# Bias tables read turned from repeated lines in DRAM, statistics taken batch by batch, gates clipped as columns

## The chip, the cores and the metric

The kernel runs on one core of one Trainium2 chip. The metric is the device time of one launch in microseconds; the runs of the kernel before and of the changed kernel are compared by their medians.

## The reference

A transformer block with adaptive layer norm: 8 batches of 512 tokens, width 128; attention with 16 heads of 64 and a relative-position bias of 32 buckets; then a mixture of 8 experts (the two best by score) of hidden width 352. All in float32.

```python
mod = (silu(c) @ wmod).reshape(8, 6, 1, 128)
sa, ca, ga, sb, cb, gb = (mod[:, i] for i in range(6))
ga = (2 * (ga >= 0) - 1) * maximum(abs(ga), 0.25)          # gb alike
h = layernorm(x) * (1 + ca) + sa
q, k, v = h @ Wq, h @ Wk, h @ Wv                           # 16 heads of 64
bias = transpose(rel_bias[buckets(key - query)], (2, 0, 1))
scores = q @ k.T * 0.25 + bias                             # per head, 512 x 512
x = x + ga * ((softmax(scores) @ v) @ Wo)
h = layernorm(x) * (1 + cb) + sb
score, chosen = top_k(h @ Wg.T, 2)
y = sum(score[e] * ((silu(h @ W1[e].T) * (h @ W2[e].T)) @ W3[e].T) for e in chosen)
x = x + gb * y
```

## The kernel before

The kernel has two parts: attention, batch by batch, which also routes the tokens of the batch before to their experts, and then the experts. A batch of attention is eight slots, one for each pair of heads. In slot p TensorE makes the scores of pair p, the low-precision scores for the row maxima of pair p + 1, the projections of pair p + 2 and the weighted values of pair p - 1, while SyncE places the operands of pair p + 2 by DMA. A bias depends only on key minus query, so a line of 1,023 values holds it for one head; a table with one shifted copy of the line in each partition (`bias_qk` in bf16 for the row maxima, `bias_kq` in float32 for the band of the scores near the diagonal) is what VectorE adds. The DMA that loads a table steps one element forwards in each partition, so the tables are loaded with their partitions in reverse, and TensorE multiplies them by a reversed identity (`flip`); ScalarE and VectorE copy them back. In the set-up the mean and variance of all eight batches are also taken, and the gates are clipped as 128 x 512 tiles.

Of the kernel before, what the change touches and what calls it, by code (L numbers as in the profile page):

```python
# [14 lines left out]
F32 = mybir.dt.float32  # L15
# [42 lines left out]
def shape_constants():  # L58
# [10 lines left out]
    onehot = np.zeros((NBUCKET, n1 + n2 + NT * S), np.float32)  # L69
    onehot[bucket(np.arange(n1) - (S - 1)), np.arange(n1)] = 1  # L70
    onehot[bucket((P - 1) + (SAT - 1) - np.arange(n2)), n1 + np.arange(n2)] = 1
    for kt in range(NT):
        for q in range(S):
            if q < kt * P - (SAT - 1):
                onehot[NBUCKET - 1, n1 + n2 + kt * S + q] = 1
            elif q >= kt * P + P + SAT - 1:
                onehot[NBUCKET // 2 - 1, n1 + n2 + kt * S + q] = 1
    pick = np.zeros((3 * NT, S), np.float32)
    pick[:NT] = -1
    for kt in range(NT):  # L80
# [10 lines left out]
            "onehot": onehot, "pick": pick, "ident": np.eye(P, dtype=np.float32),  # L91
            "flip": np.eye(P, dtype=np.float32)[::-1]}
# [3 lines left out]
NLINE = N1 + N2  # L96

# [17 lines left out]
def build(nc, x, wq, wk, wv, wo, rel_bias, wg, w1, w2, w3, cT, wmod, onehot, pick, ident, flip,  # L115
          route, dest, pads, tri, out):
# [9 lines left out]
    with ExitStack() as whole:  # L126
# [8 lines left out]
        k.stats2 = keep("stats2", [P, NT, 6])  # L135
        k.mv2 = keep("mv2", [P, NT, 2])
        k.root = keep("root", [P, NT])
        k.root_t = keep("root_t", [P, NT])
        k.nmr2 = keep("nmr2", [P, NT])
# [82 lines left out]
        attention(nc, k, x, wq, wk, wv, wo, rel_bias, cT, wmod, onehot, pick, ident, flip, wg, w1, w2, w3, tri, route,  # L222
# [9 lines left out]
def attention(nc, k, x, wq, wk, wv, wo, rel_bias, cT, wmod, onehot, pick, ident, flip, wg, w1, w2, w3, tri, route,  # L232
# [13 lines left out]
    with ExitStack() as ctx:  # L246
# [3 lines left out]
        def sem(name):  # L250
# [20 lines left out]
        mean_var = sb("mean_var", [P, B * NT, 2])  # L271
        rstd = sb("rstd", [P, B * NT])
        nmr = sb("nmr", [P, B * NT])
# [3 lines left out]
        g_ffn = probs[:, 0, 0].rearrange("p t s -> p (t s)")[:, 0:B * D].rearrange("p (b d) -> p b d", d=D)  # L277
        tri_f = probs[:, 0, 1, 0, 0:P]
        x_all = probs[:, 0, 0].rearrange("p t s -> p (t s)").rearrange(
            "p (b d) -> p b d", d=D)  # L280
        x_all2 = probs[:, 0, 1].rearrange("p t s -> p (t s)").rearrange("p (b d) -> p b d", d=D)
        w_raw = probs[:, 1].rearrange("p a t s -> p (a t s)")[:, 0:3 * H * DK]
        onehot_sb = v_sb[0:NBUCKET].rearrange("p t s -> p (t s)")[:, 0:NLINE + NT * S]
        bias_w = h_tmp[0:NBUCKET, 0:H]
        lines = o_sb[0:H].rearrange("p t s -> p (t s)")[:, 0:NLINE + NT * S]
        wmod_sb = probs[:, 1].rearrange("p a t s -> p (a t s)")[:, 3 * H * DK:3 * H * DK + 6 * D]
        c_rep = half_sum[:, :].rearrange("p (b d) -> p b d", d=D)
        far_hi = kab[0:H, 0].rearrange("p a b s -> p (a b s)")
        far_lo = kab[0:H, 1].rearrange("p a b s -> p (a b s)")
        flip_sb = residue[:, 0:P]  # L290
        flip_bf = inv_sum.bitcast(BF16)[:, 0:P]
        stats1 = sums[:, 0:6 * B * NT].rearrange("p (t s) -> p t s", s=6)
        lines_bf = x_out[0:H].rearrange("p t d -> p (t d)").bitcast(BF16)[:, 0:N1]


        in_x = sem("in_x"); in_w = sem("in_w"); in_s = sem("in_s"); in_wo = sem("in_wo")
        in_line = sem("in_line"); in_far = sem("in_far"); in_qk = sem("in_qk"); in_kq = sem("in_kq")
        in_pick = sem("in_pick"); in_flip = sem("in_flip")
        p_pe = sem("p_pe"); p_act = sem("p_act"); p_dve = sem("p_dve"); p_pool = sem("p_pool")

        kq_flip = sem("kq_flip"); kq_done = sem("kq_done")
        qk_flip = sem("qk_flip"); qk_done = sem("qk_done")
        flip_bf_ready = sem("flip_bf_ready"); stats_ready = sem("stats_ready")
        mod_read = sem("mod_read"); gates_read = sem("gates_read")
        cleared = sem("cleared")
        d_chain = sem("d_chain")
# [3 lines left out]


        LINES_BF, FAR_DONE, C_REP = 1, 2, 3

        A_FAR, A_EXP, A_WEIGHT, A_SQRT = 1, 2, 3, 6
        E_MOD, E_GATES = 1, 2

# [67 lines left out]
        with nc.Block() as block:  # L384

            lowered_lines = [(a, min(a + 512, NLINE + NT * S)) for a in range(0, NLINE + NT * S, 512)]
            NL = len(lowered_lines)

            @block.sync
            def _(sp):  # L390
                sp.dma_start(onehot_sb, onehot).then_inc(in_s, 16)
                sp.dma_start(bias_w, rel_bias).then_inc(in_s, 16)
                sp.dma_start(eye[:, :], ident).then_inc(in_s, 16)
                sp.dma_start(flip_sb, flip).then_inc(in_flip, 16)
                sp.dma_start(small[:, 0, :], cT).then_inc(in_s, 16)
                sp.dma_start(wmod_sb, wmod).then_inc(in_s, 16)
                sp.dma_start(x_all, x[0:4].rearrange("b (t p) d -> p (b t) d", p=P)).then_inc(in_x, 16)
                sp.dma_start(x_in[:, :, :], x[0].rearrange("(t p) d -> p t d", p=P)).then_inc(x_landed, 16)
                sp.dma_start(x_all2, x[4:8].rearrange("b (t p) d -> p (b t) d", p=P)).then_inc(in_x, 16)
                for i, w in enumerate((wk, wq, wv)):  # L400
                    sp.dma_start(w_raw[:, i * H * DK:(i + 1) * H * DK], w).then_inc(in_w, 16)
                sp.dma_start(wo_sb[:, :, :], wo.rearrange("(g p) n -> p g n", p=P)).then_inc(in_wo, 16)
                sp.dma_start(picked, pick).then_inc(in_pick, 16)


                sp.wait_ge(p_act, NL)
                sp.dma_start(line_dram, lines[:, 0:NLINE]).then_inc(in_line, 16)
                sp.wait_ge(p_dve, LINES_BF)
                sp.dma_start(line_bf_dram, lines_bf).then_inc(in_line, 16)
                sp.wait_ge(p_dve, FAR_DONE)  # L410
                sp.dma_start(far_dram[:, 0:NT, :], raw(far_hi).rearrange("p (t s) -> p t s", t=NT)).then_inc(in_far, 16)
                sp.dma_start(far_dram[:, NT:, :], raw(far_lo).rearrange("p (t s) -> p t s", t=NT)).then_inc(in_far, 16)
                sp.wait_ge(in_line, 32)
# [4 lines left out]
                sp.wait_ge(in_wo, 16)  # L418

                sp.wait_ge(cleared, 1)  # L420
                sp.wait_ge(in_pick, 16)
                for buf in range(2):
                    for h in range(2):
                        o = DK * (1 - h)
                        sp.dma_start(kab[o:o + 3 * NT, buf, h, 1, :].bitcast(F32),
                                     picked).then_inc(in_pick, 16)
                sp.wait_ge(in_pick, 80)
                sp.wait_ge(in_x, 32)
                sp.wait_ge(stats_ready, 1)
                sp.dma_start(tri_f, tri).then_inc(in_route, 16)  # L430
                sp.dma_start(wg_sb[:, :], wg).then_inc(in_route, 16)
                sp.dma_start(lead_sb[:, :], route[:, 0:2 * NE]).then_inc(in_route, 16)
                sp.dma_start(dest_sb[:, :, :, :], dest.rearrange("p (b t k) -> p b t k", b=B, t=NT)
                             ).then_inc(in_route, 16)

            @block.gpsimd
            def _(pool):
                for s, n in counted:
                    pool.sem_inc(s, n)
                nc.gpsimd.memset(minus_ones[:, :], -1.0).then_inc(p_pool, 1)  # L440
                nc.gpsimd.memset(row_max[:, :, :], 0.0)
                nc.gpsimd.memset(ones[:, :], 1.0)
                nc.gpsimd.memset(taken[:, 0, NT, :], 0.0)
                for i in range(3):
                    nc.gpsimd.memset(small[:, 5 + i, :], EPS if i == 0 else 0.0).then_inc(p_pool, 1)
                nc.gpsimd.memset(qb[:, :, :, :].bitcast(F32), 0.0)
                pool.wait_ge(in_far, 32)
                nc.gpsimd.memset(kab[:, :, :, :, :].bitcast(F32), 0.0).then_inc(cleared, 1)

            chained = [0]  # L450

            def step(ins):

                chained[0] += 1
                ins.then_inc(d_chain, 1)
# [1605 lines left out]
```

## Time and profile before

| | |
|---|---|
| time, median of 3 runs | 1244.13 us (1241.55 to 1244.21) |
| the profiled execution: time, span | 1245.14 us, 1243.3 us |
| TensorE (PE) busy | 1146.6 us, 92% of the span |
| VectorE (DVE) busy | 928.6 us, 75% |
| ScalarE (ACT) busy | 731.2 us, 59% |
| GpSimd (POOL) busy | 739.4 us, 59% |

```profile
## 2 busy tenths in 40 slices
PE   4779999999999999999999999999999996899994
DVE  4566896788678959885888589858985885565667
PEclk9779999999999999999999999999999998899996
DMA  6834464355454445553655364435463572143227
```

Each digit is the busy share of one fortieth of the span (31 us) in tenths; PEclk is the TensorE clock that was granted, in tenths of full speed, and DMA the mean share in which the 16 DMA engines were busy. The set-up is the first two slices and part of the third.

### The profile page before, as it was taken

Reading aid. Unit: us, or ns where it says so; the run is one execution under the profiler, and the core shown is the slowest. Engines: PE = TensorE matmul, PEld = TensorE weight load, DVE = VectorE, ACT = ScalarE, POOL = GpSimd, SP = SyncE. Lnnn points to the kernel's source line nnn. Section 1 sums busy time; section 2 is a strip of 40 time slices with the busy share of each in tenths; the row PEclk is TensorE's granted clock in tenths of the full one; section 3 lists DMA queues with packets and bytes.
Section 4 is the critical chain, followed back from the end, with each engine's and each line's share of the span. In section 5 each row is a group of like instructions: output and inputs, shape, how many; then the busy total and the mean of one; then the engine's idle time right before and its main releaser. Section 6 shows DMA issues by size and latency. Waiting matters only on the chain. (4 is left out here: it accounts for less than half of the span.)

```text
span 1243.3 us, 20205 instructions
## 1 busy us (share of the span) xinstructions
PE 1146.6 (92%) x5632; PEld 650.1 (52%) x5632; DVE 928.6 (75%) x2543; ACT 731.2 (59%) x1210; POOL 739.4 (59%) x594
## 2 busy tenths in 40 slices
PE   4779999999999999999999999999999996899994
PEld 1345444544554464446444644464446443899993
DVE  4566896788678959885888589858985885565667
ACT  4526767566656656665766576756665663444441
POOL 0104765567766767675867586857685774364442
PEclk9779999999999999999999999999999998899996
DMA  6834464355454445553655364435463572143227
GB/s 189 256 79 105 110 146 117 93 129 117 115 125 115 112 108 128 126 129 78 149 134 117 73 164 115 116 96 136 113 147 94 117 203 75 53 130 79 63 66 222
DMA packets 110662, 150.34 MB, mean 121 GB/s; under 512 B 16605, under 2 KB 54766, under 8 KB 110474
## 3 DMA queue, kind: packets, MB, share of 16 engines
q1 hardware_dynamic: 102010, 138.03, 45.5%
q0 software_dynamic: 4320, 8.92, 2.1%
q10 hardware_dynamic: 4224, 2.10, 0.6%
q8 instruction: 50, 0.82, 0.3%
q14 instruction: 58, 0.48, 0.1%
HBM read 34.46 MB, written 14.82 MB: 40 GB/s over the span
## 5 line engine op out<-in xcount | busy, mean ns | idle before, releaser
L675 POOL TENSOR_TENSOR half_sum<-probs 128x1024 f32<-128x1024 f32 x126 | 299.1, 2374 | 204.4 <-ACT probs L829 196.7
L1004 DVE CUSTOM_DVE_ANT_0 ps<-ps,bias_qk 128x512 f32<-128x512 f32 x512 | 344.6, 715 | 69.2 <-PE ps L1314 65.4
L829 ACT ACTIVATE probs<-ps 128x1024 f32<-128x1024 f32 x256 | 257.3, 1022 | 51.1 <-DVE ps L1015 50.7
L1396 PE MATMUL ps<-probs,v_sb 128*64 128x512 f32 x1024 | 261.4, 611 | 0.0
L1015 DVE TENSOR_TENSOR ps<-ps,bias_kq 128x218 f32<-128x218 f32 (+1 forms) x512 | 198.3, 439 | 73.8 <-PE ps L1379 73.5
L680 POOL TENSOR_TENSOR key_sum<-half_sum 128x512 f32<-128x512 f32 x126 | 183.1, 1453 | 51.5 <-PE ps L1416 42.1
L1367 PE MATMUL ps<-qa,kab 128*128 128x512 f32 x512 | 169.8, 433 | 23.3 <-ACT probs L829 18.8
L1379 PE MATMUL ps<-qb,kab 128*128 128x512 f32 x512 | 154.0, 402 | 0.0
L1314 PEld LDWEIGHTS ps<-k_bf,q_bf 64*128 64x128 bf16 x512 | 24.5, 93 | 184.1 <-DVE row_max L1004 118.9
L1655 POOL DMA_INDIRECT y_dram<-y_sb,rows x71 | 68.6, 966 | 84.8 <-ACT y_sb L1676 82.1
L662 POOL TENSOR_TENSOR residue<-sums,inv_sum 128x512 f32<-128x512 f32 x63 | 80.4, 1277 | 60.3 <-ACT inv_sum L845 60.3
L1367 PEld LDWEIGHTS ps<-qa,kab 128*128 128x128 f32 x512 | 82.2, 190 | 61.1 <-ACT probs L829 40.3
L851 ACT ACTIVATE qb<-ps 4x512 fp32r<-4x512 f32 x128 | 75.5, 590 | 64.6 <-PE ps L1300 61.9
L835 ACT ACTIVATE sums<-ps 128x512 f32<-128x512 f32 x63 | 37.7, 598 | 124.5 <-PE ps L1416 124.4
L1379 PEld LDWEIGHTS ps<-qb,kab 128*128 128x128 f32 x512 | 93.7, 189 | 32.2 <-issue 13.1
L1396 PEld LDWEIGHTS ps<-probs,v_sb 128*64 128x64 f32 x1024 | 56.7, 135 | 97.3 <-issue 97.3
L1314 PE MATMUL ps<-k_bf,q_bf 64*128 64x512 bf16 x512 | 100.5, 389 | 6.2 <-DVE row_max L1004 6.2
L1004 DVE DVE_READ_ACCUMULATOR2_ANT row_max<- 128x1 f32 x512 | 72.7, 142 | 0.0
L807 ACT ACTIVATE q_hi<-ps 128x512 fp32r<-128x512 f32 x64 | 38.2, 597 | 58.1 <-PE ps L1291 58.1
L1416 PE MATMUL ps<-key_sum,minus_ones 128*64 128x512 f32 x252 | 68.0, 616 | 2.6 <-ACT score L871 2.6
L1676 ACT ACTIVATE y_sb<-ps,rows 128x128 f32<-128x128 f32 x71 | 26.1, 368 | 74.9 <-PE ps L1966 74.9
L743 POOL DMA_INDIRECT rows_dram<-ext,slot_at x56 | 58.0, 1036 | 17.2 <-issue 11.0
(249 smaller groups left out, 1936.6 us busy)
## 6 DMA issues: line engine op xcount, KB each, us to landing
kab<-k_hi SPq DMA_DIRECT2D x128, 256.0 KB
qa<-q_hi SPq DMA_DIRECT2D x256, 128.0 KB
kab<-k_lo SPq DMA_DIRECT2D x128, 128.0 KB
qb<-q_lo SPq DMA_DIRECT2D x128, 128.0 KB
rows<-rows_dram SPq DMA_DIRECT2D x71, 65.0 KB, 1.9
x_in<-x SPq DMA_DIRECT2D x16, 256.0 KB, 3.3
y_in<-y_dram SPq DMA_DIRECT2D x8, 512.0 KB, 6.8
bias_qk<-line_bf_dram SPq DMA_DIRECT2D x1, 3584.0 KB, 14.5
```

Of the source, the lines that this page charges most:

```text
L662: nc.gpsimd.tensor_tensor(residue[:, :], sums[:, :], inv_sum[:, :], ALU.mult).then_inc(residue_ready, 1)
L675: nc.gpsimd.tensor_tensor(half_sum[:, :], pr[:, 0:2, :].rearrange("p t s -> p (t s)"), pr[:, 2:4, :].rearrange("p t s -> p (t s)"), ALU.ad ...
L680: nc.gpsimd.tensor_tensor(key_sum[:, h, :], half_sum[:, 0:S], half_sum[:, S:], ALU.add).then_inc(keys_summed, 1)
L829: nc.scalar.activation(probs[:, p % 2, h, kt:kt + 2, :], ST[:, kt:kt + 2, :], ACT.Exp).then_inc(p_ready, 1)
L851: nc.scalar.activation(qb[o:o + NT, p % 2, h, :], MX[o:o + NT, 0, :], ACT.Copy).then_inc(m_placed, 1)
L1004: nc.vector.tensor_tensor_reduce(out=MX[:, i % 2, :], in0=MX[:, i % 2, :], in1=bias_qk[:, (2 * p + h) % H, off:off + S], scale=1.0, scalar ...
L1015: ins = nc.vector.tensor_tensor(ST[:, kt, lo:hi], ST[:, kt, lo:hi], bias_kq[:, 2 * p + h, off:off + hi - lo], ALU.add)
L1314: nc.tensor.matmul(MX[:, h, :], q_bf[rows(h), p % 2, t * P:(t + 1) * P], k_bf[rows(h), p % 2, :], start=True, stop=True).then_inc(mx_mm, 1)
L1367: nc.tensor.matmul(ST[:, kt, :], kab[:, p % 2, h, 0, kt * P:(kt + 1) * P], qa[:, p % 2, h, :], start=True, stop=False)
L1379: ins = nc.tensor.matmul(ST[:, kt, :], kab[:, p % 2, h, 1, kt * P:(kt + 1) * P], qb[:, p % 2, h, :], start=False, stop=True)
L1396: ins = nc.tensor.matmul(PV[rows(h), :], v_sb[:, kt, n * DK:(n + 1) * DK], probs[:, p % 2, h, kt, :], start=kt == 0, stop=kt == NT - 1)
L1655: nc.gpsimd.indirect_dma_start(y_dram, bass.IndirectOffsetOnAxis(y_rows[:, i % RING, D + 1:D + 2].bitcast(U32), 0), y_sb[:, i % RING, :], ...
```

## The change

The lines are written to DRAM 23 times each (`COPIES`), one copy after another, and the tables are read from there with two partition steps, one line less 16 elements and one line less 1 element, so that each partition starts one element further back: they land in order and are not reversed on TensorE. They are read pair by pair (`tables`), the later pairs between the placements of the first batch's slots, and `row_maxima` of the first batch waits for its pair's. The rows for the far parts of the bias are made by one matmul of a block matrix. The mean and variance of a batch's tokens are no longer taken for all batches in the set-up: `aggregate`, in slot 2 of the batch before, takes them together with those of the routed tokens, and `roots` and `refine_root` handle both. The gates are clipped as 128 x 16 columns, multiplied into an identity by GpSimd, and spread over the partitions by four matmuls with a matrix of ones in the first slot. The set-up's loads are issued from two queues, SyncE's and ScalarE's.

```diff
+TURN = 16
+COPIES = P // TURN + TURN - 1
...
-    line_dram = nc.dram_tensor("line_dram", [H, NLINE], F32, kind="Internal").ap()
-    line_bf_dram = nc.dram_tensor("line_bf_dram", [H, N1], BF16, kind="Internal").ap()
+    line_dram = nc.dram_tensor("line_dram", [H, COPIES, N2], F32, kind="Internal").ap()
+    line_bf_dram = nc.dram_tensor("line_bf_dram", [H, COPIES, N1], BF16, kind="Internal").ap()
...
-                src = bass.AP(line_bf_dram.tensor, 0, [[1, P], [N1, H], [1, T1W]])
-                sp.dma_start(bias_qk[:, :, :], src).then_inc(in_qk, 16)
-                src = bass.AP(line_dram.tensor, N1, [[1, P], [NLINE, H], [1, BANDW]])
-                sp.dma_start(bias_kq[:, :, :], src).then_inc(in_kq, 16)
...
-                dve.wait_ge(in_x, 32)
-                for t in range(B * NT):
-                    src = x_all[:, t, :] if t < 16 else x_all2[:, t - 16, :]
-                    ins = nc.vector.bn_stats(stats1[:, t, :], src)
-                step(ins)
-                for t in range(B * NT):
-                    ins = nc.vector.bn_aggr(mean_var[:, t, :], stats1[:, t, :])
-                ins.then_inc(stats_ready, 1)
...
+                def tables(p):
+
+                    for h in (2 * p, 2 * p + 1):
+                        src = bass.AP(line_bf_dram.tensor, h * COPIES * N1 + P - 1,
+                                      [[N1 - TURN, P // TURN], [N1 - 1, TURN], [1, T1W]])
+                        sp.dma_start(bias_qk[:, h, :], src).then_inc(in_table[p], 16)
+                        src = bass.AP(line_dram.tensor, h * COPIES * N2 + P - 1,
+                                      [[N2 - TURN, P // TURN], [N2 - 1, TURN], [1, BANDW]])
+                        sp.dma_start(bias_kq[:, h, :], src).then_inc(in_table[p], 16)
+
+                sp.dma_start(x_in[:, :, :], x[0].rearrange("(t p) d -> p t d", p=P)).then_inc(x_landed, 16)
+                sp.dma_start(onehot_sb, onehot).then_inc(in_s, 16)
+                sp.dma_start(bias_w, rel_bias).then_inc(in_s, 16)
+                for i, w in enumerate((wk, wq)):
+                    sp.dma_start(w_raw[:, i * H * DK:(i + 1) * H * DK], w).then_inc(in_w, 16)
+                sp.dma_start(picked, pick).then_inc(in_pick, 16)
+
+                for j, some in enumerate((slice(0, 4), slice(4, H))):
+                    heads = len(range(H)[some])
+                    sp.wait_ge(line_bf_ready, 1)
+                    sp.dma_start(line_bf_dram[some], lines_bf[some].unsqueeze(1).to_broadcast([heads, COPIES, N1])
+                                 ).then_inc(in_line[j], 16)
+                    sp.wait_ge(line_ready, 1)
+                    sp.dma_start(line_dram[some], lines[some].unsqueeze(1).to_broadcast([heads, COPIES, N2])
+                                 ).then_inc(in_line[j], 16)
+                sp.wait_ge(far_hi_ready, 1)
+                sp.wait_ge(far_lo_ready, 1)
+                for kt in range(NT):
+                    sp.dma_start(far_dram[:, kt::NT, :], o_sb[kt * H:(kt + 1) * H, 1:3, :]).then_inc(far_stored, 16)
+                sp.wait_ge(in_line[0], 32)
+                tables(0)
+                tables(1)
+                sp.wait_ge(set_up, KAB_ZERO)
+                sp.wait_ge(qb_cleared, 1)
+                sp.wait_ge(in_pick, 16)
+                for buf in range(2):
+                    for h in range(2):
+                        o = DK * (1 - h)
+                        sp.dma_start(kab[o:o + 3 * NT, buf, h, 1, :].bitcast(F32),
+                                     picked).then_inc(in_pick, 16)
                 place_pair(0, 0)
+                sp.wait_ge(in_line[1], 32)
+                tables(2)
                 load_x(1)
                 place_pair(0, 1)
-                sp.wait_ge(gates_read, 1)
-                sp.dma_start(gate_dram, g_ffn).then_inc(gate_stored, 16)
+                tables(3)
                 for p in FIRST:
                     slot(0, p)
+                    tables(p + 4)
+                sp.wait_ge(gate_copied, 4)
+                sp.dma_start(gate_dram, g_ffn.rearrange("p (b d) -> p b d", d=D)).then_inc(gate_stored, 16)
...
                 for b in range(B - 1):
                     for nb, p in ROUND:
                         slot(b + nb, p)
+                        if (b, nb) == (0, 0) and p + 4 < NP:
+                            tables(p + 4)
                         if (nb, p) == (1, 1):
...
+                pool.wait_ge(gate_ready, 1)
+                pool.wait_ge(in_eye, 16)
+                for r in range(4):
+                    for i in range(4):
+                        ins = nc.gpsimd.tensor_scalar(gate_rhs[:, r, i * D:(i + 1) * D], eye[:, :],
+                                                      gate_small[:, 3, r // 2, 4 * (r % 2) + i:4 * (r % 2) + i + 1],
+                                                      None, ALU.mult)
+                    ins.then_inc(rhs_ready, 1)
...
                 def roots(r):
 
-                    act.wait_ge(r_aggr, r + 1)
-                    act.wait_ge(r_norm, r)
-                    nc.scalar.activation(root_t[:, :], mv2[:, :, 1], ACT.Ln, bias=small[:, 5, 0:1]).then_inc(r_log, 1)
-                    act.wait_ge(r_log, r + 1)
-                    nc.scalar.activation(root[:, :], root_t[:, :], ACT.Exp, scale=-0.5).then_inc(r_root, 1)
+                    n, of = r + 2, both(r)
+                    act.wait_ge(r_aggr, n + 1)
+                    if r >= 0:
+                        act.wait_ge(r_norm, r)
+                    nc.scalar.activation(root_t[:, of, :], mv2[:, of, :, 1], ACT.Ln, bias=small[:, 5, 0:1]
+                                         ).then_inc(r_log, 1)
+                    act.wait_ge(r_log, n + 1)
+                    nc.scalar.activation(root[:, of, :], root_t[:, of, :], ACT.Exp, scale=-0.5).then_inc(r_root, 1)
...
+                def gates(r):
+
+                    act.wait_ge(gate_mm, r + 1)
+                    dst = (g_attn.rearrange("p b d -> p (b d)") if r < 2 else g_ffn)[:, r % 2 * S:(r % 2 + 1) * S]
+                    nc.scalar.activation(dst, PV, ACT.Copy).then_inc(gate_copied, 1)
+
...
                 def normalise(b):
 
-                    dve.wait_ge(x_landed, at(b, 16, 16))
+                    dve.wait_ge(r_refined, b + 1)
                     dve.wait_ge(xt_done, at(b, 1, 0))
                     if b >= 2:
                         dve.wait_ge(r_xt, b - 1)
                     for t in range(NT):
-                        at_t = bass.ds(b * NT + t, 1)
-                        ins = nc.vector.tensor_scalar(xn[:, t, :], x_in[:, t, :], rstd[:, at_t],
-                                                      nmr[:, at_t], ALU.mult, ALU.add)
+                        ins = nc.vector.tensor_scalar(xn[:, t, :], x_in[:, t, :], root[:, 1, t:t + 1],
+                                                      nmr2[:, 1, t:t + 1], ALU.mult, ALU.add)
                     ins.then_inc(xn_ready, 1)
...
                             dve.wait_ge(max_t_mm, at(b, NP, p))
+                            if b == 0 and p < NP:
+                                dve.wait_ge(in_table[p], 64)
...
                 def aggregate(r):
-                    dve.wait_ge(r_stats, r + 1)
-                    dve.wait_ge(r_norm, r)
-                    for t in range(NT):
-                        ins = nc.vector.bn_aggr(mv2[:, t, :], stats2[:, t, :])
+                    n = r + 2
+                    if n < B:
+                        dve.wait_ge(x_landed, at(n, 16, 16))
+                        for t in range(NT):
+                            ins = nc.vector.bn_stats(stats2[:, 1, t, :], x_in[:, t, :])
+                        step(ins)
+                    if r >= 0:
+                        dve.wait_ge(r_stats, r + 1)
+                        dve.wait_ge(r_norm, r)
+                    for i in range(2)[both(r)]:
+                        for t in range(NT):
+                            ins = nc.vector.bn_aggr(mv2[:, i, t, :], stats2[:, i, t, :])
                     ins.then_inc(r_aggr, 1)
...
-                    if p == 2 and b >= 1:
+                    if p == 2:
                         aggregate(b - 1)
-                    if p == 3 and b >= 1:
+                    if p == 3:
                         refine_root(b - 1)
...
+                raw_g = modT[:, 2::3, :]
+                step(nc.vector.tensor_scalar(gate_small[:, 0], raw_g, -1.0, None, ALU.mult))
+                step(nc.vector.scalar_tensor_tensor(out=gate_small[:, 1], in0=gate_small[:, 0], scalar=0.25, in1=raw_g,
+                                                    op0=ALU.max, op1=ALU.max))
+                step(nc.vector.tensor_scalar(gate_small[:, 2], raw_g, 0.0, 2.0, ALU.is_ge, ALU.mult))
+                nc.vector.scalar_tensor_tensor(out=gate_small[:, 3], in0=gate_small[:, 2], scalar=-1.0,
+                                               in1=gate_small[:, 1], op0=ALU.add, op1=ALU.mult).then_inc(gate_ready, 1)
...
-                for j, g in enumerate((g_attn, g_ffn)):
-                    for half in range(2):
-                        raw_g = ps[:, 2 * j + half, :].rearrange("p (b d) -> p b d", d=D)
-                        dst = g[:, 4 * half:4 * half + 4, :]
-                        tmp = xn[:, :, :]
-                        step(nc.vector.tensor_scalar(tmp, raw_g, -1.0, None, ALU.mult))
-                        step(nc.vector.scalar_tensor_tensor(out=dst, in0=tmp, scalar=0.25, in1=raw_g,
-                                                            op0=ALU.max, op1=ALU.max))
-                        step(nc.vector.tensor_scalar(tmp, raw_g, 0.0, 2.0, ALU.is_ge, ALU.mult))
-                        step(nc.vector.scalar_tensor_tensor(out=dst, in0=tmp, scalar=-1.0, in1=dst,
-                                                            op0=ALU.add, op1=ALU.mult))
...
+                def gates(r):
+
+                    pe.wait_ge(rhs_ready, r + 1)
+                    pe.wait_ge(gate_copied, r) if r else pe.wait_ge(far_lo_ready, 1)
+                    nc.tensor.matmul(PV, ones_f[:, :], gate_rhs[:, r, :], start=True, stop=True).then_inc(gate_mm, 1)
...
+                pe.wait_ge(in_s, 32)
+                for i, (a, e) in enumerate(((0, S), (S, N1), (N1, NLINE))):
+                    nc.tensor.matmul(ps[0:H, i, 0:e - a], bias_w, onehot_sb[:, a:e],
+                                     start=True, stop=True).then_inc(early_mm, 1)
+                pe.wait_ge(c_ready, 1)
+                pe.wait_ge(in_c, 32)
+                for j in range(6):
+                    ins = nc.tensor.matmul(ps[:, 3, j * B:(j + 1) * B], wmod_sb[:, j * D:(j + 1) * D],
+                                           small[:, 4, :], start=True, stop=True)
+                ins.then_inc(early_mm, 1)
+                pe.wait_ge(in_far, 80)
+                nc.tensor.matmul(PV[0:NT * H], far_w, far_map, start=True, stop=True).then_inc(early_mm, 1)
+                pe.wait_ge(in_eye, 16)
                 transpose_tokens(0)
                 pe.wait_ge(h_tmp_ready, at(0, 1, 1))
+                pe.wait_ge(wr_lo, 1)
                 project_keys(0, 0)
+                pe.wait_ge(wr_lo, 2)
                 project_queries(0, 0)
 
-                pe.wait_ge(flip_bf_ready, 1)
-                pe.wait_ge(in_qk, 16)
-                pe.wait_ge(mod_read, 1)
-                for n in range(2 * H):
-                    if n >= 2:
-                        pe.wait_ge(qk_done, n - 1)
-                    half = n % 2 * (T1W // 2)
-                    nc.tensor.matmul(ps[:, 4 + n % 2, 0:T1W // 2], flip_bf,
-                                     bias_qk[:, n // 2, half:half + T1W // 2],
-                                     start=True, stop=True).then_inc(qk_flip, 1)
-                pe.wait_ge(in_kq, 16)
-                pe.wait_ge(gates_read, 1)
-                for h in range(H):
-                    if h >= 4:
-                        pe.wait_ge(kq_done, h - 3)
-                    nc.tensor.matmul(ps[:, h % 4, 0:BANDW], flip_sb, bias_kq[:, h, :],
-                                     start=True, stop=True).then_inc(kq_flip, 1)
-                pe.wait_ge(qk_done, 2 * H)
                 maxima_scores(0, 0, (0, 1, 2, 3))
                 project_keys(0, 1)
                 maxima_scores(0, 0, (4, 5))
                 project_queries(0, 1)
                 maxima_scores(0, 0, (6, 7))
+                pe.wait_ge(in_pick, 80)
+                pe.wait_ge(in_wo, 16)
+                pe.wait_ge(set_up, ALL_SET)
```

## Rows read from the trace of the kernel before

**Rows 1.** Timeline of the set-up: start us, length us, engine, line, operation, count [idle before].

```profile
40.97 0.47 PE L1289 MATMUL ps<-h_hi,wqk_h 128*128 128x512 f32 x1 [2.38 <-DVE h_lo L977]
...
44.56 0.97 PE L1494 MATMUL ps<-bias_qk,inv_sum 128*128 128x448 bf16 x2
...
64.36 10.01 PE L1502 MATMUL ps<-bias_kq,residue 128*128 128x308 f32 x32
...
74.30 0.39 PE L1314 MATMUL ps<-k_bf,q_bf 64*128 64x512 bf16 x2
```

**Rows 2.** Timeline of slot 2 of the second batch.

```profile
238.02 0.37 DVE L1058 BATCH_NORM_AGGREGATE mv<-stats 128x2 f32<-128x6 f32 x4
...
240.00 0.52 SPq L589 DMA_DIRECT2D x_in<-x  x1
...
240.35 1.08 PE L1416 MATMUL ps<-key_sum,minus_ones 128*64 128x512 f32 x4
```

**Rows 3.** The loads of x on line 589: from issue to landing.

```profile
DMA to landing us min/median/max: 2.9/3.4/3.7
```

More of the change, by code:

```diff
@@ L134, in build @@
         k.modT = keep("modT", [P, 6, B])
[L135 to L139, printed above, removed]
+        k.stats2 = keep("stats2", [P, 2, NT, 6])
+        k.mv2 = keep("mv2", [P, 2, NT, 2])
+        k.root = keep("root", [P, 2, NT])
+        k.root_t = keep("root_t", [P, 2, NT])
+        k.nmr2 = keep("nmr2", [P, 2, NT])
         k.score = keep("score", [P, NT, NE])
@@ L303, in attention @@
-        flip_bf_ready = sem("flip_bf_ready"); stats_ready = sem("stats_ready")
-        mod_read = sem("mod_read"); gates_read = sem("gates_read")
-        cleared = sem("cleared")
+        lines = o_sb[0:H, 0, 0:N2]
+        lines_bf = x_out[0:H].rearrange("p t d -> p (t d)").bitcast(BF16)[:, 0:N1]
+        far_hi = o_sb[0:NT * H, 1, :]
+        far_lo = o_sb[0:NT * H, 2, :]
+        tri_f = o_sb[:, 3, 0:P]
+        gate_rhs = o_sb[:, 4:8, :]
+        g_ffn = ext.rearrange("p t k r -> p (t k r)")[:, 0:B * D]
@@ new lines, in attention @@
+        in_s = sem("in_s"); in_c = sem("in_c"); in_eye = sem("in_eye"); in_far = sem("in_far")
+        in_w = sem("in_w"); in_wv = sem("in_wv"); in_wo = sem("in_wo"); in_pick = sem("in_pick")
+        in_line = [sem(f"in_line_{j}") for j in range(2)]
+        in_table = [sem(f"in_table_{p}") for p in range(NP)]
+        set_up = sem("set_up"); qb_cleared = sem("qb_cleared")
+        early_mm = sem("early_mm"); line_ready = sem("line_ready"); line_bf_ready = sem("line_bf_ready")
+        c_exp = sem("c_exp"); c_ready = sem("c_ready"); gate_ready = sem("gate_ready")
@@ L436, in _ @@
[L436 to L448, printed above, removed]
@@ L516, in _ @@
-            @block.tensor
-            def _(pe):
-                pe.wait_ge(in_s, 80)
-                for i, (a, e) in enumerate(lowered_lines):
-                    if i >= 8:
-                        pe.wait_ge(p_act, i - 7)
-                    nc.tensor.matmul(ps[0:H, i % 8, 0:e - a], bias_w, onehot_sb[:, a:e],
-                                     start=True, stop=True).then_inc(p_pe, 1)
-                pe.wait_ge(p_dve, C_REP)
-                pe.wait_ge(p_act, NL)
-                for j in range(6):
-                    ins = nc.tensor.matmul(ps[:, 4, j * B:(j + 1) * B], wmod_sb[:, j * D:(j + 1) * D],
-                                           small[:, 4, :], start=True, stop=True)
-                ins.then_inc(p_pe, 1)
-                for j in range(2):
-                    gate = wmod_sb[:, (2 + 3 * j) * D:(3 + 3 * j) * D]
-                    for b in range(B):
-                        rep = c_rep[:, b, :]
-                        ins = nc.tensor.matmul(ps[:, 2 * j + b // 4, (b % 4) * D:(b % 4 + 1) * D],
-                                               rep, gate, start=True, stop=True)
-                ins.then_inc(p_pe, 1)
@@ L657, in _ @@
             def _(pool):
+                nc.gpsimd.memset(far_w, 0.0).then_inc(set_up, 1)
+                nc.gpsimd.memset(small[:, 5, :], EPS).then_inc(set_up, 1)
+                for s, n in counted:
+                    pool.sem_inc(s, n)
+                nc.gpsimd.memset(row_max[:, :, :], 0.0).then_inc(set_up, 1)
+                nc.gpsimd.memset(kab[:, :, :, :, :].bitcast(F32), 0.0).then_inc(set_up, 1)
+                nc.gpsimd.memset(minus_ones[:, :], -1.0).then_inc(set_up, 1)
+                nc.gpsimd.memset(ones[:, :], 1.0).then_inc(set_up, 1)
+                nc.gpsimd.memset(ones_f[:, :], 1.0).then_inc(set_up, 1)
+                nc.gpsimd.memset(taken[:, 0, NT, :], 0.0).then_inc(set_up, 1)
+                pool.wait_ge(gate_ready, 1)
[6 more added lines that the diff above has]
+                    ins.then_inc(rhs_ready, 1)
+                pool.wait_ge(in_pick, 80)
                 def inverse_residue(b, p):
@@ new lines, in _ @@
+                nc.scalar.dma_start(wmod_sb, wmod).then_inc(in_c, 16)
+                nc.scalar.dma_start(eye[:, :], ident).then_inc(in_eye, 16)
+                nc.scalar.dma_start(far_map, far).then_inc(in_far, 16)
+                act.wait_ge(set_up, FAR_ZERO)
+                for kt in range(NT):
+                    nc.scalar.dma_start(far_w[kt * NBUCKET:(kt + 1) * NBUCKET, kt * H:(kt + 1) * H], rel_bias
+                                        ).then_inc(in_far, 16)
+                nc.scalar.dma_start(w_raw[:, 2 * H * DK:3 * H * DK], wv).then_inc(in_wv, 16)
@@ new lines, in _ @@
+                nc.scalar.dma_start(wo_sb[:, :, :], wo.rearrange("(g p) n -> p g n", p=P)).then_inc(in_wo, 16)
+                act.wait_ge(early_mm, LINE_BF_MM)
+                nc.scalar.activation(lines_bf, ps[0:H, 0:2, :].rearrange("p a s -> p (a s)")[:, 0:N1], ACT.Copy
+                                     ).then_inc(line_bf_ready, 1)
+                act.wait_ge(set_up, EPS_SET)
+                roots(-2)
+                act.wait_ge(in_w, 32)
+                high_part(0, wqk_h[:, 0, :])
@@ L1162, in slot @@
                         low_tokens(b + 1)
-                    if p == 2 and b >= 1:
+                    if p == 2:
                         aggregate(b - 1)
-                    if p == 3 and b >= 1:
+                    if p == 3:
                         refine_root(b - 1)
@@ new lines, in _ @@
+                step(nc.vector.tensor_scalar_add(small[:, 2, :], small[:, 1, :], 1.0))
+                step(nc.vector.reciprocal(small[:, 3, :], small[:, 2, :]))
+                nc.vector.tensor_tensor(small[:, 4, :], small[:, 3, :], small[:, 0, :], ALU.mult).then_inc(c_ready, 1)
+                dve.wait_ge(early_mm, LINES_MM)
+                nc.vector.tensor_copy(lines, ps[0:H, 2, 0:N2]).then_inc(line_ready, 1)
+                refine_root(-2)
+                normalise(0)
+                dve.wait_ge(early_mm, MOD_MM)
@@ L1202, in _ @@
+                for j in range(6):
+                    src = ps[:, 3, j * B:(j + 1) * B]
+                    if j in (1, 4):
+                        ins = nc.vector.tensor_scalar_add(modT[:, j, :], src, 1.0)
+                    else:
+                        ins = nc.vector.tensor_copy(modT[:, j, :], src)
+                step(ins)
                 modulate(0)
+                low_part(0, wqk_l[:, 0, :], wqk_h[:, 0, :])
                 low_tokens(0)
+                low_part(1, wqk_l[:, 1, :], wqk_h[:, 1, :])
```

303 lines of the change are left out of this document (117 added, 186 removed).

## The prediction

> Two stretches decide this change: the set-up, and slot 2 of every batch from the second on.
>
> Set-up. TensorE begins the first key projection at 40.97 us, the 32 reversals of the query-side table at 44.56, those of the key-side table at 64.36, and only at 74.30 the first maxima scores, behind which the steady slots follow [rows 1]. The reversals go: 74.3 - 44.6 = 29.7 us straight off the path. The statistics of all eight batches, four of the seven one-hot matmuls and the wide gate clipping leave the stretch ahead of or beside it, so the projection itself should start about 10 us earlier. The copies of the lines must still be written and four heads of table read, by DMA, before the first maxima. I put these at about 35 us: 39 us gained. Four gate matmuls and the per-pair table loads then share the first slots; that is cheap.
>
> Steady state. The statistics of the next batch's tokens now sit on VectorE in front of the aggregation in slot 2, and wait for x. The aggregation stands at 238.02, but SyncE issues the load of x only at 240.00, after eight placements and the store of x1 [rows 2], and it lands 3.4 us later [rows 3]: VectorE would stand still for 243.4 - 238.0 = 5.4 us. TensorE has the denominators until 241.43 [rows 2] and then needs row maxima that VectorE has not made; it resumes near 246. That is about 4.5 us per batch in a stretch where TensorE is over 95% busy, so not recovered. It falls on six batches (the first has its x early, the last loads none): 27 us given back.
>
> Sum: 1244 - 39 + 27 = 1232 us. The strongest way to the other side: the tables arrive late, so that only 30 us are gained, and each stall grows to 6.5 us because TensorE's clock falls after it: 1244 - 30 + 39 = 1253 us.
>
> I predict 1231 us, range 1212 to 1246; faster by over 0.2% 0.80, within 0.2% 0.09, slower by over 0.2% 0.11.

## The result

The changed kernel is slower.

| | median | range | ratio to the kernel before |
|---|---|---|---|
| before | 1244.17 us (4 runs) | 1241.55 to 1244.58 | |
| changed | 1275.22 us (4 runs) | 1272.38 to 1276.06 | 1.025, 95% interval 1.0229 to 1.0271 |

The profiled execution of the changed kernel took 1272.38 us, its span is 1270.3 us. These are the lines of its page that answer to those shown of before, busy tenths in 40 slices:

```profile
PE   4189999899979997999899979998999998599994
DVE  4159885788578856885788568857885887485667
PEclk9999999899989998999899989998999999799997
DMA  7667753455445444553565346535552753143227
```

The set-up is shorter, but in its second slice TensorE is busy one tenth of the time. And the clock line has something new: during attention it dips in every fourth slice, six times in all, where before it was level. (The 9s at its very start say nothing: this trace has no record of the clock before 72.0 us, and the page prints full clock where there is none.)

To see where the time went, take from both traces the moment at which TensorE begins to transpose the row maxima, which is the start of a slot (worked out from the traces):

| | before | changed | changed minus before |
|---|---|---|---|
| start of batch 0, slot 0 | 83.4 us | 66.1 us | -17.3 |
| slot 2 of batches 1 to 6, each | 12.8 us | 20.0, 21.4, 22.0, 20.1, 21.7, 20.0 us | +48.5 in all |
| every other slot up to there, in all | | | -0.4 |
| start of batch 7, slot 7 | 1021.8 us | 1052.5 us | +30.7 |

So the set-up gave 17.3 us, and one slot of each of six batches took back 48.5 us. The sum, +30.7 us, is close to the difference of the medians (1275.22 - 1244.17 = 31.05). The two profiled executions differ by less, 27.0 us (spans 1270.3 and 1243.3): behind the start of batch 7, slot 7, that of the changed kernel was 3.7 us shorter (217.8 against 221.5 us). The change leaves that part, mostly the experts, nearly as it was, and over the seven traces of this case it took 217.2 to 221.5 us.

This is slot 2 of the second batch (batch 1) in the changed kernel: start us, length us, engine, line, operation [idle before, released by]. It answers to [rows 2] and [rows 3].

```profile
219.39 0.78 DVE L964 TENSOR_TENSOR ps<-ps,bias_kq 128x218 f32<-128x218 f32 x2 [0.44 <-PE ps L1362]
...
222.40 1.08 PE L1401 MATMUL ps<-key_sum,minus_ones 128*64 128x512 f32 x4
222.44 0.49 SPq L413 DMA_DIRECT2D x_in<-x  x1
225.61 0.87 DVE L1008 BATCH_NORM_STATS2 stats<-x_in 128x6 f32<-128x128 f32 x4 [5.44 <-DMA x_in<-x]
226.51 0.64 DVE L1015 BATCH_NORM_AGGREGATE mv<-stats 128x2 f32<-128x6 f32 x8
227.07 0.75 DVE L964 TENSOR_TENSOR ps<-ps,bias_kq 128x308 f32<-128x308 f32 x2
...
229.18 0.61 PE L1297 MATMUL ps<-k_bf,q_bf 64*128 64x512 bf16 x2 [5.70 <-DVE row_max L953]
```

VectorE ends the first band of the slot at 220.17 and stands still for 5.44 us until x lands; then it has 1.5 us of statistics and aggregation before the second band. TensorE runs out of work when the denominators are done, at 223.48, and idles for 5.70 us. Over the six batches VectorE's standstill was 5.3 to 6.3 us and TensorE's idle time 5.6 to 6.6 us. Busy time of each engine in the stretches around that idle time (us, PE, PEld, DVE, ACT, POOL, granted clock, DMA share, GB/s) shows what comes after:

```profile
219.00:225.60 6.60, 4.36 (x18) 1.50 (x16) 0.78 (x2) 1.66 (x3) 0.38 (x1) 1.00 0.75 181
225.60:229.20 3.60, 0.02 (x2) 0.03 (x2) 3.56 (x19) 1.32 (x3) 0.25 (x1) 0.51 0.01 2
229.20:232.60 3.40, 3.40 (x9) 2.23 (x9) 2.76 (x8) 2.14 (x4) 3.32 (x2) 0.52 0.00 0
```

The granted clock falls from 1.00 to 0.50 while TensorE is idle, and is still there in the first 3.3 us of its work after it (the trace has the low level from 225.6 to 232.5 us). Two matmuls of the key projection begin 0.43 us apart there (231.59 and 232.02), against 0.23 us in the kernel before at 1.00 (242.71 and 242.94). In the kernel before, the same stretch of slot 2 and 400 us of attention looked like this, with TensorE at 98 and 97%:

```profile
237.00:243.60 6.60, 6.46 (x29) 2.88 (x27) 5.61 (x20) 4.98 (x9) 3.66 (x3) 1.00 0.73 178
200.00:600.00 400.00, 388.38 (x1836) 199.80 (x1835) 312.66 (x865) 257.17 (x390) 269.75 (x207) 1.00 0.49 115
```

The waits of VectorE (engine and line, waited for: us in total, times, longest us) in the changed kernel:

```profile
DVE stats L1008 <- DMA x_in<-x: 35.9, 7, 6.3
DVE ps L953 <- DMA bias_kq<-line_dram: 22.9, 1, 22.9
```

The first line is the six standstills and the wait for the first load of the kernel (1.05 us). The second is the set-up: the row maxima of the first pair wait 22.9 us for their tables. The timeline of the set-up shows why the tables were late:

```profile
12.49 4.11 SPq L453 DMA_DIRECT2D line_bf_dram<-x_out  x1
...
16.64 3.95 SPq L456 DMA_DIRECT2D line_dram<-o_sb  x1
...
21.20 17.05 SPq L461 DMA_DIRECT2D far_dram<-o_sb  x4
...
25.61 0.61 PE L1297 MATMUL ps<-k_bf,q_bf 64*128 64x512 bf16 x2 [1.35 <-ACT q_bf L712]
38.29 2.51 SPq L438 DMA_DIRECT2D bias_qk<-line_bf_dram  x1
...
48.56 0.70 DVE L953 CUSTOM_DVE_ANT_0 ps<-ps,bias_qk 128x512 f32<-128x512 f32 x1 [22.95 <-DMA bias_kq<-line_dram]
...
60.25 0.60 ACT L697 ACTIVATE k_hi<-ps 128x512 fp32r<-128x512 f32 x1 [33.75 <-DMA qb<-q_lo]
```

TensorE makes its first maxima scores at 25.61 us, against 74.30 before [rows 1]. But SyncE spends 17.05 us on issuing four small stores behind the repeated lines, so the first table load is issued at 38.29 and the first row maxima are taken at 48.56. Later, the high parts of the keys of pair 1, whose projection is done at 52.2, wait until 60.25 for the last placement of pair 0: ScalarE writes them into the buffer (`k_hi`) that the placements of pair 0 read, and waits for all of those.

### The profile page after: what moved, and what is told of

Read it like the earlier page. It is cut to its first block and busy times, and to the rows that moved or that the text cites. A ratio compares the mean times of both kernels' runs of the same rounds, so it can differ in the third digit from the quotient of the medians.

```text
span 1270.3 us, 20008 instructions
## 1 busy us (share of the span) xinstructions
PE 1121.3 (88%) x5538; PEld 635.5 (50%) x5538; DVE 913.1 (72%) x2510; ACT 712.2 (56%) x1177; POOL 745.7 (59%) x609
## 5 line engine op out<-in xcount | busy, mean ns | idle before, releaser
L1350 PE MATMUL ps<-qa,kab 128*128 128x512 f32 x512 | 172.4, 439 | 21.5 <-ACT probs L720 17.2
L1362 PEld LDWEIGHTS ps<-qb,kab 128*128 128x128 f32 x512 | 95.1, 192 | 32.7 <-issue 12.1
L1272 PE MATMUL ps<-h_hi,wqk_h 128*128 128x512 f32 x128 | 60.6, 474 | 13.2 <-DVE k_lo L931 10.4
```

The costliest lines, as they stand in the source:

```text
L1350: nc.tensor.matmul(ST[:, kt, :], kab[:, p % 2, h, 0, kt * P:(kt + 1) * P], qa[:, p % 2, h, :], start=True, stop=False)
L1362: ins = nc.tensor.matmul(ST[:, kt, :], kab[:, p % 2, h, 1, kt * P:(kt + 1) * P], qb[:, p % 2, h, :], start=False, stop=True)
```

## Experiments

### x loaded ahead of the placements

The changed kernel with one move in SyncE's order: the load of x, with the store of x1 that stands in front of it, goes ahead of slot 1's placements.

```diff
                     for nb, p in ROUND:
-                        slot(b + nb, p)
-                        if (b, nb) == (0, 0) and p + 4 < NP:
-                            tables(p + 4)
                         if (nb, p) == (1, 1):
                             store_x1(b)
                             if b + 2 < B:
                                 load_x(b + 2)
                             else:
                                 load_residual(B - 1)
-                        elif (nb, p) == (0, 4):
+                        slot(b + nb, p)
+                        if (b, nb) == (0, 0) and p + 4 < NP:
+                            tables(p + 4)
+                        if (nb, p) == (0, 4):
```

> The changed kernel with one move: in the round of slot 1, SyncE stores x1 and issues the load of the next batch's x ahead of the placements of pair 3 instead of behind them. VectorE still takes the statistics batch by batch, in the same place. Theory A (VectorE stands still for x, and all that follows from that standstill is the loss): slot 2 of batches 1 to 6 falls from 20.0-22.0 us to within a few tenths of the 12.8 us that it took before, the granted clock no longer falls to 0.5 once per batch, and the time falls by about 6 x 8.1 = 48 us less the 1.5 us of statistics and aggregation that stay on VectorE in each batch: 1228 to 1238 us, below the kernel before. Theory B (the statistics themselves, the wider root operations or the table loads crowd the slots): slot 2 stays above 15 us and the time stays above 1255 us.

Measured: 1225.84 us (1223.89 to 1228.12), ratio to the kernel before 0.986 (0.9837 to 0.9883). Slot 2 of batches 1 to 6 took 13.0 us each. In its timeline x is issued at 208.60, and the statistics follow the first band with no wait:

```profile
208.60 0.44 SPq L413 DMA_DIRECT2D x_in<-x  x1
...
217.62 0.78 DVE L964 TENSOR_TENSOR ps<-ps,bias_kq 128x218 f32<-128x218 f32 x2 [0.42 <-PE ps L1362]
218.31 0.86 DVE L1008 BATCH_NORM_STATS2 stats<-x_in 128x6 f32<-128x128 f32 x4
219.20 0.64 DVE L1015 BATCH_NORM_AGGREGATE mv<-stats 128x2 f32<-128x6 f32 x8
219.76 0.75 DVE L964 TENSOR_TENSOR ps<-ps,bias_kq 128x308 f32<-128x308 f32 x2
```

Theory A holds and B falls: the place in the queue is worth 1275.2 - 1225.8 = 49 us. The time is a little under the range I gave, because the 1.5 us of statistics that stay on VectorE cost only 0.2 us per batch when there is no standstill with them.

### The wait alone, in the kernel before

The aggregation in slot 2 waits for x to land; no statistics move.

```diff
                 def aggregate(r):
+                    if r + 2 < B:
+                        dve.wait_ge(x_landed, at(r + 2, 16, 16))
                     dve.wait_ge(r_stats, r + 1)
```

> The kernel before, set-up and all, with one wait added: the aggregation in slot 2 waits for the next batch's x to land (nothing reads it there). No statistics move. Theory A: slot 2 of batches 1 to 6 grows from 12.8 to about 19-21 us, the clock falls after each, and the kernel takes 1283 to 1292 us. Theory B: a wait of about 5 us is made up within the batch (VectorE is busy only 75%), and the kernel stays under 1260 us.

Measured: 1281.21 us in one run, beside a median of 1242.94 us for the kernel before, run along with it. Slot 2 took 18.3, 18.9, 19.0, 18.8, 19.1 and 18.9 us. The wait, and what it stops:

```profile
240.53 0.52 SPq L589 DMA_DIRECT2D x_in<-x  x1
...
243.69 0.38 DVE L1060 BATCH_NORM_AGGREGATE mv<-stats 128x2 f32<-128x6 f32 x4 [5.04 <-DMA x_in<-x]
...
246.10 0.61 PE L1316 MATMUL ps<-k_bf,q_bf 64*128 64x512 bf16 x2 [4.13 <-DVE row_max L1004]
```

A wait that no data needs, put into the kernel before, costs 38 us. Slot 2 is at the low end of what I expected or a little below it (19 to 21), and the total just under the range: without the statistics behind the wait, TensorE idles 4.1 us here instead of 5.7, and in each of the six batches the clock was down for 3.4 us, against 6.8 to 10.2 us in the changed kernel (from the clock's records in the traces).

### x loaded ahead of the last two placements

```diff
-                def place_pair(b, p):
+                def place_pair(b, p, between=None):
...
+                    if between:
+                        between()
                     sp.wait_ge(q_lo_ready, at(b, NP, p + 1))
...
-                def slot(b, p):
-                    place_pair(b, p + 2)
+                def slot(b, p, between=None):
+                    place_pair(b, p + 2, between)
...
-                        slot(b + nb, p)
+                        slot(b + nb, p, (lambda: load_x(b + 2)) if (nb, p) == (1, 1) and b + 2 < B else None)
...
                             store_x1(b)
-                            if b + 2 < B:
-                                load_x(b + 2)
-                            else:
+                            if b + 2 >= B:
                                 load_residual(B - 1)
```

> The changed kernel with the load of the next x issued ahead of the last two placements of pair 3 and of the x1 store, about 2 us earlier than in the changed kernel: VectorE's standstill should shrink from 5.4 to about 3.4 us. If the loss goes one to one with the standstill and the clock still falls after it, slot 2 takes 18 to 20 us and the kernel about 1263 us. If a shorter standstill leaves the clock up, slot 2 takes about 16.5 us and the kernel about 1250 us.

Measured: 1260.61 us in one run. Slot 2 took 18.8, 18.8, 19.5, 18.0, 19.0 and 19.1 us.

```profile
219.41 0.40 SPq L415 DMA_DIRECT2D x_in<-x  x1
...
222.74 0.87 DVE L1008 BATCH_NORM_STATS2 stats<-x_in 128x6 f32<-128x128 f32 x4 [3.42 <-DMA x_in<-x]
```

The first case: 2.0 us less standstill (in the batch shown; 2.3 on average) gives 2.0 us less per batch (48.5 - 36.5 = 12 us over six batches), and the clock still fell each time (3.4 to 6.8 us long). So a standstill of 3.4 us is not short enough to be free. But the standstill is not the whole loss, as the three kernels side by side show (sums over slot 2 of the six batches, us, worked out from the traces):

| | VectorE's standstill | TensorE idle | granted clock at 0.50 while TensorE works again | growth of slot 2 |
|---|---|---|---|---|
| changed | 34.9 | 36.4 | 26.3 | 48.5 |
| the wait alone, in the kernel before | 32.5 | 27.1 | 20.1 | 36.4 |
| x ahead of the last two placements | 21.3 | 22.9 | 29.9 | 36.5 |

The idle time and half of the work time at the lower level add up to 49.5, 37.1 and 37.8 us, within 1.3 us of the growth. The last two kernels lose the same, though TensorE idles 4.2 us less in the last: there the clock stayed down longer.

### Lines of four heads only

On top of the first experiment. The lines of heads 4 to 15 are not stored; their tables are read from the lines of heads 0 to 3.

```diff
-                        src = bass.AP(line_bf_dram.tensor, h * COPIES * N1 + P - 1,
+                        src = bass.AP(line_bf_dram.tensor, h % 4 * COPIES * N1 + P - 1,
...
-                        src = bass.AP(line_dram.tensor, h * COPIES * N2 + P - 1,
+                        src = bass.AP(line_dram.tensor, h % 4 * COPIES * N2 + P - 1,
...
-                for j, some in enumerate((slice(0, 4), slice(4, H))):
+                for j, some in enumerate((slice(0, 4),)):
...
-                sp.wait_ge(in_line[1], 32)
```

> The kernel of the first run (x loaded ahead of the placements) with the repeated lines stored for the first four heads only; the tables of the other heads are read from those four, so the bias of heads 4 to 15 is that of heads 0 to 3. It takes away 1.0 MB of stores and leaves the table loads as they are. Theory C (the stores of repeated lines, 23 packets of about 300 ns one after another from each partition, hold back the far rows and the first tables): SyncE issues the first table load near 28 us instead of 38.3, slot 0 begins near 56 us instead of 66, and the time is 8 to 11 us under the first run's. Theory D (the table loads or the rest of the set-up set the start): slot 0 begins within 2 us of 66 and the time is the same.

Measured: 1212.74 us (1211.01 to 1213.25), ratio 0.9744 (0.9722 to 0.9766), 13.1 us under the first experiment. Slot 0 of batch 0 began at 53.1 us instead of 65.3. SyncE's part of the timeline:

```profile
21.34 5.91 SPq L461 DMA_DIRECT2D far_dram<-o_sb  x4
27.46 0.64 SPq L438 DMA_DIRECT2D bias_qk<-line_bf_dram  x1
```

Theory C holds as far as it goes: the stores of the repeated lines held the queue. It does not tell yet whether that is their bytes or how they are spread.

### One store for all 16 heads

On top of the first experiment; same bytes, same packets.

```diff
-                for j, some in enumerate((slice(0, 4), slice(4, H))):
+                for j, some in enumerate((slice(0, H),)):
...
-                sp.wait_ge(in_line[1], 32)
```

> The kernel of the first run (x loaded ahead of the placements) with the repeated lines of all 16 heads stored by one DMA for each table instead of two (heads 0 to 3, then heads 4 to 15). The bytes, the packets and the tables are the same. Theory E (each line's 23 packets go out one after another on one DMA engine; the stores of 4 and of 12 heads share four engines, which carry 46 packets of each kind): with 16 lines on 16 engines the stores take 23 x (307 + 266) ns = 13 us instead of 26, SyncE issues the first table load near 28 us instead of 38.4, slot 0 begins near 54 us instead of 65.5, and the time is 1212 to 1218 us. Theory F (the 1.4 MB themselves, or the place that they are written to, set the pace at about 75 GB/s): slot 0 stays near 65 us and the time near 1226 us.

Measured: 1212.59 us (1212.19 to 1214.15), ratio 0.9757 (0.972 to 0.9794). Slot 0 began at 53.2 us, and the first row maxima were taken at 34.65:

```profile
21.58 5.74 SPq L461 DMA_DIRECT2D far_dram<-o_sb  x4
27.56 0.67 SPq L438 DMA_DIRECT2D bias_qk<-line_bf_dram  x1
...
34.65 0.70 DVE L952 CUSTOM_DVE_ANT_0 ps<-ps,bias_qk 128x512 f32<-128x512 f32 x1 [8.65 <-DMA bias_kq<-line_dram]
```

The same stretches of the set-up, first of this kernel and then of the changed one (the clock of 1.00 stands where neither trace has a record):

```profile
12.00:16.00 4.00, 4.00 (x13) 2.37 (x12) 2.35 (x15) 1.43 (x2) 0.00 (x0) 1.00 0.98 136
16.00:20.00 4.00, 1.21 (x6) 0.84 (x5) 2.78 (x4) 1.22 (x2) 0.00 (x0) 1.00 0.92 98
20.00:24.00 4.00, 2.50 (x5) 1.54 (x6) 2.78 (x7) 1.23 (x2) 1.70 (x3) 1.00 0.90 95
24.00:28.00 4.00, 1.25 (x4) 0.10 (x2) 0.69 (x1) 2.17 (x3) 4.00 (x8) 1.00 0.91 114
```

```profile
12.00:16.00 4.00, 4.00 (x13) 2.37 (x13) 1.99 (x13) 1.32 (x3) 0.00 (x0) 1.00 0.35 65
16.00:20.00 4.00, 1.21 (x5) 0.83 (x4) 3.17 (x4) 0.94 (x2) 0.00 (x0) 1.00 0.56 60
20.00:24.00 4.00, 2.50 (x6) 1.16 (x4) 2.40 (x7) 1.23 (x2) 2.08 (x4) 1.00 0.70 73
24.00:28.00 4.00, 0.87 (x3) 0.10 (x2) 0.69 (x1) 2.17 (x3) 4.00 (x8) 1.00 0.75 79
28.00:32.00 4.00, 0.00 (x0) 0.00 (x0) 0.00 (x0) 0.00 (x0) 3.22 (x6) 1.00 0.70 75
32.00:36.00 4.00, 0.00 (x0) 0.00 (x0) 0.00 (x0) 0.00 (x0) 0.00 (x0) 1.00 0.37 44
36.00:40.00 4.00, 0.00 (x0) 0.00 (x0) 0.00 (x0) 0.00 (x0) 0.00 (x0) 1.00 0.31 37
```

The next to last number is the share of the DMA engines that were busy: 0.90 to 0.98 here, and 0.31 to 0.75 in the changed kernel. The packets of the repeated lines show the same, and how they go out (all of this is worked out from the traces):

| | packets of 2,046 bytes | packets of 1,740 bytes | under way at a time |
|---|---|---|---|
| lines of four heads only | 92, from 12.4 to 20.5 us | 92, from 19.9 to 27.1 us | 3.7 from 14 to 19 us |
| one store for all 16 heads | 368, from 12.5 to 20.6 us | 368, from 19.9 to 27.2 us | 14.8 from 14 to 19 us |
| changed, heads 0 to 3, then 4 to 15 | 368, from 12.6 to 34.8 us | 368, from 19.6 to 41.5 us | 3.7 from 14 to 17 us, 11.1 from 18 to 31 us, 3.7 from 33 to 40 us |

- The 23 copies of a line go out one after another. Four lines run as four rows: from 14 to 17 us each packet of 2,046 bytes starts 340 ns after the one ahead of it in its row; in the other two kernels it is 333 ns, and 287 ns for the 1,740 bytes in all three. A packet itself took 307 to 313 ns and 265 to 266 ns (medians). Four times the packets took no longer: 8.1 us for 92 of the 2,046 bytes and 8.1 us for 368.
- The two stores of the changed kernel share four rows. Though the lines of all 16 heads had been issued by 20.6 us, there were never more than 12 of these packets under way at a time, except for 12 ns in all (13). The last 92 of the 2,046 bytes, 23 for each of four lines, start at 26.3 us and end at 34.8. As they start, the packets of 1,740 bytes under way fall from 10.8 (25 to 26 us) to 7.4 (27 to 28 us), by 3.4, or four rows; and the last of the 1,740 bytes go on, 3.7 at a time, to 41.5. So four rows carried two lines each, 46 packets of each size.
- A row comes to one of the 16 engines in the profile's share: 3.7 of 16 is 0.23, the share from 16 to 20 us with the lines of four heads, and 14.8 of 16 is 0.92, the share in the same stretch with one store; in the changed kernel it was 0.70 from 28 to 32 us, at 11.1 packets. The trace does not say which engine carried a packet.

Theory E holds, with a row in the place of its engine; F falls, since all the bytes are there.

## Why the prediction was wrong

**The cause of the measured outcome.** The change made VectorE wait, in slot 2 (the third of the eight slots of a batch) of six of the eight batches, for a load of x that SyncE issues behind twelve placements and a store. VectorE stood still for 5.3 to 6.3 us each time, TensorE then idled for 5.6 to 6.6 us, and its granted clock fell from 1.00 to 0.50. The slot grew from 12.8 to 20.0-22.0 us, 48.5 us in all, against 17.3 us won in the set-up. With the load of x issued ahead of the placements (with the store of x1 that stands in front of it), and nothing else altered, slot 2 took 13.0 us and the kernel 1225.84 us instead of 1275.22, 1.4% less than before the change. With that wait alone put into the kernel before, the kernel went from 1242.94 to 1281.21 us.

**The forecast named the right mechanism and had both of its sizes wrong, each on the hopeful side.** It set 39 us of gain against 27 us of loss and came out 12 us faster; the measured terms are 17.3 and 48.5. Its worst case, 30 us gained and 6.5 us lost per batch (1253 us), was still too mild in both.

**The loss per batch: 4.5 us forecast, 8.1 measured.** The standstill itself was read well: 5.4 us, from the place of the aggregation, the issue of the load and its 3.4 us to landing; the changed kernel has 5.44 us in the batch looked at and 5.8 on average. The step that failed is the next one, from VectorE's standstill to TensorE's loss. Two things were left out of it. First, when x lands, VectorE still does 0.87 us of statistics and 0.64 us of aggregation (0.37 before the change) before the band and the maxima that TensorE waits for. So TensorE idled 5.70 us in that batch and not 4.5; with the wait alone, without the statistics behind it, it idled 4.13 us behind a standstill of 5.04. When VectorE did not stand still, the same 1.5 us cost 0.2 us per batch: they are dear only behind a wait. Second, the clock. The forecast had its fall only in the worst case. In the changed kernel it fell at every one of the six standstills, for 6.8 to 10.2 us, of which 3.1 to 5.7 us were work at a granted clock of 0.50. In the batch looked at, 5.70 us of idle time and half of 3.3 us make 7.4 us, and the slot grew by 7.2. Over the six batches, 36.4 of the 48.5 us were idle time of TensorE; the other 12.1 us fit the clock (half of 26.3 us of work at the lower level is 13.1). No run held the clock up, so that share is read from the traces.

**That a busy TensorE would not make the time up was right.** VectorE is busy only 72 to 75% of the span, which invites the thought that it catches up. It does, but TensorE, at 97% in these stretches (388 of 400 us before), has nothing to catch up with. Two runs bear it out. With the wait alone, 27.1 us of idle time in six batches made slot 2 grow by 36.4 us in all. With x loaded 2.0 us earlier, ahead of the last two placements (1260.61 us), TensorE idled 22.9 us in all and slot 2 grew by 36.5: the loss is never less than the idle time, and the stretch at the lower clock comes on top.

**The gain in the set-up: 39 us forecast, 17.3 measured.** The forecast put the stores of the repeated lines and the reading of the first tables at about 35 us and let slot 0 begin about 44 us into the kernel; the first row maxima were taken at 48.6 us and slot 0 began at 66.1. Two readings were wrong.

- The stores of the copies got no duration of their own. They are 736 packets of 2,046 or 1,740 bytes, and a packet took 307 or 266 ns, against 105 ns for the 16 packets in which the kernel before stored its one bf16 line per head. The 23 copies of a line went out one after another, one every 333 ns or 287 ns, which is 23 x (333 + 287) ns = 14.3 us for both tables; with all heads in one store it was 14.7 us (12.5 to 27.2). The store was split into heads 0 to 3 and heads 4 to 15, and in four of the 12 rows two lines went out behind each other: 28.5 us by the same sum, and 28.9 us in the trace (12.6 to 41.5). With all 16 heads in one store, and the same bytes, the first row maxima were taken at 34.65 us, slot 0 began 12.1 us earlier (53.2 us instead of 65.3, both with x loaded early) and the kernel took 1212.59 us instead of 1225.84. With the lines of heads 4 to 15 left out it took 1212.74 us: once the lines are spread, three quarters of them are free. The rows are read from the traces: with the split store 3.7, then 11.1, then again 3.7 packets of the lines were under way at a time, with the single one 14.8, and the busy share of the DMA engines was 0.31 to 0.75 and 0.90 to 0.98. Why four lines of the second store went behind those of the first, with 12 packets under way and not 16, is not shown.
- Behind the tables, the placements of pair 0 are issued from 48.5 to 56.3 us, after eight table loads and four copies into `kab`. ScalarE cannot write the keys of pair 1 until they have landed: it waited from 52.2 to 60.25 us. In the kernel before, the pair 0 placements ran beside the reversals and that wait was nothing (projection done and copy begun within 0.1 us, at 77.6). This is 8.0 us more of the missing 21.7 (12.1 + 8.0 = 20.1). The single store did not remove it: there the first row maxima came when the forecast had them, the wait was 9.1 us (38.3 to 47.4), and slot 0 was 9 us late. This wait is read from the traces; no run took it away.

**What was right in the set-up.** The reversals were on the path and went: TensorE made its first maxima scores at 25.6 us instead of 74.3. The first projection began at 19.5 us instead of 41.0, 21 us earlier and not the 10 of the forecast, which was worth nothing here, since the tables came last. The per-batch root operations, the gates in slot 0 (21.7 us against 22.3 before) and the later table loads cost nothing that shows: outside slot 2 of six batches and the set-up, all slots together differ by 0.4 us.

## What to carry to other kernels

- When work that reads a load is moved to an earlier point in an engine's order, look up when that load is issued, not only how long it takes, and what stands ahead of it in the issuing queue. Here the remedy was an issue order, worth 49 us, with the work left where the change put it.
- An idle time of the engine that bounds the kernel can cost more than itself: add the work that stands between the end of the wait and what that engine needs, and half of the work that it then does at the lower clock (here 26.3 us of it over six batches, next to 36.4 us of idle time).
- A store that repeats a few partitions many times took as long as the packets that went out behind each other in one row, whatever the bytes in all: 8.1 us for 23 packets of 2,046 bytes from each of 4 partitions, and 8.1 us for 23 from each of 16. Count the packets of a row, and look in the trace whether parts of a split store share rows: here the parts of 4 and of 12 lines did, and both tables took 28.9 us instead of 14.7.

## What the runs showed of the hardware that was not expected

- A 2,046-byte packet from SBUF to DRAM took 105 ns (median) where 16 partitions sent one each, and 307 to 313 ns where one partition sent 23 in a row, with 4 or 16 of them under way alike. What makes it three times as long is open; no run was made on it.
- SyncE needed 3.3 to 4.6 us to issue each of four small stores behind the long ones, 17.05 us in all, where most issues take 0.4 to 0.7 us. With all lines in one store the four took 5.74 us, with only the lines of four heads stored 5.91. Everything behind them in SyncE's order waited, whatever it was. What holds such an issue back is not shown.
- Clock: an idle time of 4.1 us of TensorE was followed by 3.4 us at a granted clock of 0.50 (with a wait for x put into the kernel before), and one of 5.7 us by 6.8 us that began before it ended (the changed kernel). What the fall costs differs from batch to batch with how much of the low stretch falls on work: in batch 1 it was 3.3 us and slot 2 took 20.0 us, in batch 5 5.2 us and 21.7 us, with 6.8 us at the low level in both; in batch 3 it was 5.7 of 10.2 us, and 22.0 us.
